# A decoder layer whose opening gets an order of its own, with its weights loaded in parts

### What does this kernel compute?

```python
# x (8, 256, 128), context (8, 512, 128), float32; 16 heads of 8 in the cross-attention; 8 experts of 352
x = layernorm(x + self_attention(x))            # one head of 128: softmax(q k^T / sqrt(8)) v, then Wo
x = layernorm(x + cross_attention(x, context))  # q from x; k, v from the context; 16 heads
x = layernorm(x + experts(x))                   # argmax router; silu(x gate^T) * (x up^T), down
```

### What was edited?

- The steps of rounds -2 and -1 leave the common loop and run in lists of their own (OPENING for TensorE with the bank of each step, DVE_OPENING for VectorE; ScalarE and GpSimd have the same steps written out). k2 and v2 of element 0 stand beside the first self-attention's qk1 and s1; the second self-attention's qk1 and s1 stand inside the first's chain; p1T, v1, y1, x1T of the second follow q2.
- A third bank, Z, in the idle psO, holds the second qk1. xTb gets two buffers, each with its semaphore.
- The moves of k are issued ahead of q's store. Half of q's six reloads of the opening are issued by ScalarE's queue, the other half by SyncE's.
- gu is loaded in eight parts, one an expert. Of the now twelve background loads two are issued in each round, behind that round's reloads, where all were issued at the start of round 0 ahead of them. In the rounds the order of store, moves and reloads stays.

```diff
+OPENING = (("qk1", -2, "Y"), ("k2", -1, "X"), ("s1", -2, "Y"), ("v2", -1, "X"), ("qk1", -1, "Z"), ("p1T", -2, "X"), ("v1", -2, "Y"),
+           ("y1", -2, "X"), ("s1", -1, "Y"), ("x1T", -2, "X"), ("q2", -1, "X"), ("p1T", -1, "X"), ("v1", -1, "Y"), ("y1", -1, "X"),
+           ("nk", -1, "Y"), ("nq", -1, "X"), ("x1T", -1, "Y"))
+DVE_OPENING = (("k2", -1), ("s1", -2), ("v2", -1), ("p1T", -2), ("v1", -2), ("y1", -2), ("y1_statistics", -2), ("s1", -1), ("x1", -2),
+               ("x1T", -2), ("q2", -1), ("p1T", -1), ("v1", -1), ("y1", -1), ("y1_statistics", -1), ("nk", -1), ("nq", -1), ("x1", -1), ("x1T", -1))
...
-    xTb = sb("xTb", [P, S])
+    xTb = sb("xTb", [P, 2, S])
...
+    ps = {"X": psX, "Y": psY, "Z": psO[:, 2:4].rearrange("p g s -> p (g s)")}
...
+    def load_q(eng, i, q, halves):
+        eng.wait_ge(qd_in, QD_IN * (i + 2))
+        for first in range(0, ROWS, NP):
+            n = min(NP, ROWS - first)
+            for half in halves:
+                eng.dma_start(qst[16 * first + half:16 * (first + n):2, q, half].rearrange("p u s -> p (u s)"),
+                              qd[0:n].rearrange("n (e h u) s -> h (n e) (u s)", h=2, u=U)[half]).then_inc(qst_in, 16)
...
-        for i in range(-2, B + 1):
+        for i in range(B + 1):
...
+        def load_background():
+            for dst, src in itertools.islice(background, 2):
+                sp.dma_start(dst, src).then_inc(w["background_in"], 16)
...
         load_x(0)
+        load_ctx(0)
         load_rows(0)
-        load_ctx(0)
+        load_x(1)
+        sp.wait_ge(xb_ready, 1)
+        load_rows(1)
+        move_k(-1, 0)
+        sp.wait_ge(*filled_by("v2", -1))
+        load_ctx(1)
+        load_next_x(-2)
+        store_q(-1)
+        sp.wait_ge(qst_cleared, 1)
+        load_q(sp, -1, 0, (0,))
+        sp.wait_ge(xb_ready, 2)
+        load_rows(2)
+        load_next_x(-1)
...
-            if i == 0:
-                sp.wait_ge(w["empty_ready"], 2)
-                for dst, src in w["background"]:
-                    sp.dma_start(dst, src).then_inc(w["background_in"], 16)
...
             if "k2" in steps:
                 q = 1 - p
+                sp.wait_ge(qst_in, QST_IN * (i + 1))
+                store_q(i)
                 if i >= 1:
                     sp.wait_ge(scores_done, CH * i)
+                move_k(i, q)
+                load_q(sp, i, q, (0, 1))
+                sp.wait_ge(*filled_by("v2", i))
                 if i + 2 < B:
                     load_ctx(i + 2)
                 load_next_x(i)
+                sp.wait_ge(w["empty_ready"], 2)
+                load_background()
...
+        for name, i, _ in OPENING:
+            step(name, i, i % 2)
+        pe.wait_ge(vaug_cleared, 2)
+        scores(0, 0, 0)
         rounds(pe, one)
...
+        projected(-2)
+        act.wait_ge(wvo_done, 1)
+        nc.scalar.activation(wvo[:].rearrange("p n d -> p (n d)"), psO[:, 0, 0:2 * D], ACT.Identity).then_inc(wvo_ready, 1)
+        exponentials(-2)
+        projected(-1)
+        exponentials(-1)
+        act.wait_ge(qst_cleared, 1)
+        load_q(act, -1, 0, (1,))
         rounds(act, one)
...
+        rows_and_bias(-2)
+        pieces_of_k(-1)
+        square_of_k(-1)
+        root1(-2)
+        x1_and_bias(-2)
+        rows_and_bias(-1)
+        pieces_of_q(-1)
+        square_of_q(-1)
+        root1(-1)
+        x1_and_bias(-1)
         rounds(pool, one)
...
-        w["background"] = [(w["gu"][:], gate_up)]
+        w["background"] = [(w["gu"][:, e], gate_up[:, e]) for e in range(NE)]
```

More of the change, by code:

```diff
@@ L1 @@
+import itertools
 from contextlib import ExitStack
@@ L57, in fill_numbers @@
 def fill_numbers(B):
-    at, count = {}, {"X": 0, "Y": 0}
-    for i in range(-2, B + 1):
[L61 to L65, removed]
+    at, bank_of, count = {}, {}, {"X": 0, "Y": 0, "Z": 0}
+    rounds = [(step, i, bank) for i in range(B + 1) for step, bank in ORDER if step in parts(i, B)]
+    for step, i, bank in OPENING + tuple(rounds):
+        count[bank] += 1
+        at[step, i], bank_of[step, i] = count[bank], bank
+    return at, bank_of
 def wait_apart(eng, w, sem, count):
@@ L179, in attention @@
     x_t = io["x"].rearrange("b (t p) d -> b p t d", p=P)
-    at = fill_numbers(B)
-    def number(step, i, back=0):
-        return at[step, i - back]
+    at, bank_of = fill_numbers(B)
     def x1T_of(b):
@@ L249, in attention, with filled_by, taken_from @@
     psY = ctx.enter_context(nc.psum_tensor("psY", [P, 512], F32))
[L250 to L254, removed]
+    ps = {"X": psX, "Y": psY, "Z": psO[:, 2:4].rearrange("p g s -> p (g s)")}
+    filled = {bank: sem(bank + "_filled") for bank in ps}
+    taken = {bank: sem(bank + "_taken") for bank in ps}
+    def filled_by(step, i):
+        return filled[bank_of[step, i]], at[step, i]
+    def taken_from(step, i):
+        return taken[bank_of[step, i]], at[step, i]
+    xT_in = [sem("xT_in0"), sem("xT_in1")]
+    xrow_in, ctx_in = sem("xrow_in"), sem("ctx_in")
     xb_ready, rstd1_ready, x1b_ready, rstd2_ready = (
@@ L267, in attention @@
     qmid_ready, kmid_ready, qlow_ready, klow_ready = (sem(n) for n in ("qmid_ready", "kmid_ready", "qlow_ready", "klow_ready"))
-    w["banks_taken"] = [(taken[bank], max(n for (step, _), n in at.items() if BANK[step] == bank)) for bank in ("X", "Y")]
+    w["banks_taken"] = [(taken[bank], max(n for (step, i), n in at.items() if bank_of[step, i] == bank)) for bank in ("X", "Y")]
     o_out, att_in, aT_ready = sem("outputs_out"), sem("outputs_in"), sem("aT_ready")
@@ L292, in _, with load_next_x, store_q, move_k @@
             sp.dma_start(dst, src).then_inc(w["first_in"], 16)
-        load_x = lambda b: sp.dma_start(xTb[:], io["xT"][:, bass.ds(b * S, S)]).then_inc(xT_in, 16)
+        load_x = lambda b: sp.dma_start(xTb[:, b % 2], io["xT"][:, bass.ds(b * S, S)]).then_inc(xT_in[b % 2], 16)
         load_rows = lambda b: sp.dma_start(xrow[:], x_t[bass.ds(b, 1)].rearrange("b p t d -> p (b t) d")).then_inc(xrow_in, 16)
         load_ctx = lambda b: sp.dma_start(ctxb[:], io["ctxT"][:, bass.ds(b * SC, SC)]).then_inc(ctx_in, 16)
+        def load_next_x(i):
+            if i + 4 < B:
+                sp.wait_ge(*filled_by("v1", i))
+                load_x(i + 4)
+        def store_q(i):
+            sp.wait_ge(qlow_ready, i + 2)
+            sp.dma_start(qd.rearrange("n p s -> p n s"), qsplit[:]).then_inc(qd_in, 16)
+        def move_k(i, q):
+            sp.wait_ge(klow_ready, i + 2)
+            for n, (_, piece) in enumerate(PIECES_OF_ROWS):
+                sp.dma_start(kst[16 * n:16 * n + 16, q], ksplit[:, piece]).then_inc(kst_in, 16)
+        def load_background():
+            for dst, src in itertools.islice(background, 2):
+                sp.dma_start(dst, src).then_inc(w["background_in"], 16)
+        background = iter(w["background"])
         load_x(0)
+        load_ctx(0)
         load_rows(0)
-        load_ctx(0)
[L300 to L303, removed]
+        load_x(1)
[11 more added lines that the diff above has]
+        load_next_x(-1)
         def one(i, p, steps):
@@ L327, in one @@
                     sp.dma_start(oT[:, n], rows.rearrange("e g j s -> (e g) j s")).then_inc(att_in, 16)
-            if i == -2:
-                load_next_x(i)
             if "k2" in steps:
                 q = 1 - p
[L332 to L335, removed]
+                sp.wait_ge(qst_in, QST_IN * (i + 1))
+                store_q(i)
                 if i >= 1:
                     sp.wait_ge(scores_done, CH * i)
[L338 to L348, removed]
+                move_k(i, q)
+                load_q(sp, i, q, (0, 1))
+                sp.wait_ge(*filled_by("v2", i))
                 if i + 2 < B:
-                    sp.wait_ge(filled[BANK["v2"]], number("v2", i))
                     load_ctx(i + 2)
                 load_next_x(i)
+                sp.wait_ge(w["empty_ready"], 2)
+                load_background()
         rounds(sp, one)
@@ L372, in step @@
             turn = turn_columns if beside_scores else nc.tensor.transpose
-            bank = ps[BANK[name]]
-            fill = number(name, i)
+            bank = ps[bank_of[name, i]]
+            fill = at[name, i]
             if fill > 1:
-                pe.wait_ge(taken[BANK[name]], fill - 1)
+                pe.wait_ge(taken[bank_of[name, i]], fill - 1)
             if name == "qk1":
-                pe.wait_ge(xT_in, 16 * (i + 3))
-                mm(bank[:, 0:S], w["wq1"], xTb[:])
-                last = mm(bank[:, S:2 * S], w["wk1"], xTb[:])
+                pe.wait_ge(xT_in[i % 2], 16 * ((i + 2) // 2 + 1))
+                mm(bank[:, 0:S], w["wq1"], xTb[:, i % 2])
+                last = mm(bank[:, S:2 * S], w["wk1"], xTb[:, i % 2])
             elif name == "v1":
@@ L384, in step @@
                 for n in range(QT):
-                    last = mm(bank[:, n * D:(n + 1) * D], xTb[:, n * P:(n + 1) * P], wvo[:, 0])
```

(98 more changed lines are left out.)

22 lines of the change are left out of this document (4 added, 18 removed).

### Where does the old version spend its time?

The page is one execution under the profiler, slowest core; times in us unless marked ns, Lnnn a source line. Parts: engine busy times, 40 slices in busy tenths (PEclk is TensorE's granted clock), DMA queues, the critical chain, the costliest instruction groups (busy, mean ns, idle before and its releaser), DMA issues.

```text
span 311.9 us, 10378 instructions
## 1 busy us (share of the span) xinstructions
PE 250.3 (80%) x4101; PEld 164.8 (53%) x4102; DVE 171.9 (55%) x527; ACT 169.8 (54%) x250; POOL 119.9 (38%) x162
## 2 busy tenths in 40 slices
PE   1547469969999999999999998997630699999950
PEld 1334326526666757656657654534320377787840
DVE  0245514426786786786675766615546057677660
ACT  1202027757787778777877877896310144444520
POOL 9025115015027228137236245110212017676773
PEclk9958659999999999999999999999955699999996
DMA  6001998864935946947828529430360223200000
GB/s 199 17 17 54 135 328 299 207 150 140 160 112 170 149 129 173 147 144 162 160 85 184 133 78 193 82 120 2 97 134 23 53 61 88 52 19 25 25 18 6
DMA packets 32980, 35.31 MB, mean 113 GB/s; under 512 B 3857, under 2 KB 29204, under 8 KB 32800
## 3 DMA queue, kind: packets, MB, share of 16 engines
q1 hardware_dynamic: 29792, 30.82, 41.8%
q0 software_dynamic: 1248, 2.14, 2.7%
q10 hardware_dynamic: 1888, 1.64, 1.8%
HBM read 17.13 MB, written 9.52 MB: 85 GB/s over the span
## 4 chain that ended last, share of the span: by engine, by line
PE 54%; issue 13%; DMA 10%; POOL 10%; DVE 6%; SPq 3%; ACT 3%; POOLq 0%; DVEq 0%; ACTq 0%
PE psO L358 16%; PE psS L358 15%; PE psX L358 10%; PE psY L358 10%; POOL out L1291 7%; DMA slots<-x2s,slot 2%; ACT p L509 2%; DMA oT<-outputs_and_sums 2%; DMA outputs_and_sums<-oS 2%; DMA xTb<-xT 2%; SPq L340 2%; DMA qst<-q_parts 1%; SPq L347 1%; DVE rden L671 1%; PE psG L1186 1%
## 5 line engine op out<-in xcount | busy, mean ns | idle before, releaser
L509 ACT ACTIVATE p<-psS 128x1024 f32<-128x1024 f32 x128 | 127.1, 1024 | 49.1 <-PE psS L358 48.2
L358 PE MATMUL psS<-qst,kst 128*32 128x512 bf16 x1024 | 80.1, 383 | 5.8 <-DMA qst<-q_parts 3.0
L358 PE MATMUL psO<-p,vaug 128*32 128x256 f32 x1024 | 80.3, 382 | 3.0 <-ACT p L509 1.8
L358 PEld LDWEIGHTS psS<-qst,kst 128*32 128x32 bf16 x1024 | 31.5, 97 | 28.8 <-issue 7.1
L358 PEld LDWEIGHTS psO<-p,vaug 128*32 128x32 f32 x1024 | 29.4, 109 | 25.6 <-ACT p L509 13.1
L1291 POOL DMA_INDIRECT out<-y,xs x23 | 23.8, 1037 | 5.1 <-issue 5.1
L770 POOL DMA_INDIRECT slots<-x2s,slot x16 | 16.3, 1018 | 23.6 <-DVE slot L118 20.3
L1156 DVE TENSOR_TENSOR hid<-silu,psU 128x352 f32<-128x352 f32 x23 | 12.0, 521 | 22.2 <-ACT silu L1258 22.2
L1287 POOL TENSOR_TENSOR rstd<-ve,half 128x1 f32<-128x1 f32 x23 | 13.0, 567 | 26.8 <-DVE ve L1173 26.6
L761 POOL TENSOR_TENSOR rstd<-ve,half 128x2 f32<-128x2 f32 x8 | 5.6, 705 | 42.8 <-DVE ve L567 42.8
L1258 ACT ACTIVATE silu<-psG 128x352 f32<-128x352 f32 x23 | 10.7, 464 | 19.6 <-PE psU L1186 19.6
(11 more groups left out here) (150 smaller groups left out, 421.2 us busy)
## 6 DMA issues: line engine op xcount, KB each, us to landing
kst<-ksplit SPq DMA_DIRECT2D x64, 128.0 KB, 4.4
outputs_and_sums<-oS SPq DMA_DIRECT2D x7, 512.0 KB, 2.6
qst<-q_parts SPq DMA_DIRECT2D x32, 96.0 KB
gu<-gate_up SPq DMA_DIRECT2D x1, 2816.0 KB, 11.0
ctxb<-ctxT SPq DMA_DIRECT2D x8, 256.0 KB, 3.5
oT<-outputs_and_sums SPq DMA_DIRECT2D x14, 128.0 KB
q_parts<-qsplit SPq DMA_DIRECT2D x8, 192.0 KB
xs<-slots SPq DMA_DIRECT2D x23, 66.0 KB, 1.8
```

Of the source, the lines that this page charges most:

```text
L358: return nc.tensor.matmul(out_, l, r, start=start, stop=stop, **k)
L509: nc.scalar.activation(p2[:, c % NP2, :], psS[:, c % 2, :], ACT.Exp, scale=SCALE, bias=-CEILING).then_inc(probs_ready, 1)
```

### How fast was the old version?

| | |
|---|---|
| median of 3 runs | 315.27 us (314.28 to 315.39) |
| the profiled execution's own time | 313.69 us |
| its span, first to last instruction | 311.9 us |
| mean granted TensorE clock | 0.919 of 2.4 GHz |
| busy: TensorE, VectorE, ScalarE, GpSimd | 250.3, 171.9, 169.8, 119.9 us |

### What did the forecast say?

TensorE was taken to bound the kernel once the cross-attention rounds run, waits the opening and first round; 315.27 - 5.1 (opening) - 2.8 (wait before round 1) = 307.4 us, range 304.8 to 311.0.

### Did it help?

The kernel now needs 3.5% less time.

The changed kernel takes 302.66 us (median of 4 runs, 301.13 to 304.83) against 314.77 us (median of 4, 312.7 to 315.39). The ratio is 0.9645, with a 95% interval of 0.9591 to 0.9698: faster by 3.5%, some 12 us where 7.9 were forecast, and outside the forecast range (304.8 to 311.0). The profiled execution of the changed kernel is the slowest of its four, 304.83 us.

The account below looks back on a forecast made before the run.

Parts of the forecast that it names:

- k's pieces and moves stood in q's way: Opening: 8.3 us between q's pieces ready and first q reload go to k's pieces and eight moves, issued ahead on one queue.
- this sum: Opening, q's pieces to first scores: q's store about 3 us, half of 3.8 us of reload issues, 3.5 us to landing.
- the work put into the gaps would delay the first self-attention: Opening: k2 costs 1.72 us, v2 and the second qk1 and s1 1.1 us; q's pieces ready near 29.2 us.
- the 2.8 us wait before round 1 would go: Round 0: TensorE's 2.8 us wait at 66.08 should go once two parts of weights follow each round's reloads.
- the way to a slower kernel: Round 0: TensorE stays at 1.2 GHz for most of it; with queue stalls in round 4 about 318 us; slower at 0.03.
- the two down parts in round 4: Round 4: down weights stall the queue again; together with TensorE at 1.2 GHz in round 0, about 318 us.

### Why the direction was right and the forecast gain too small

**The main cause of the outcome** is the order of the opening: the first cross-attention scores start at 33.74 us instead of 42.67. Two things had to hold for that, each shown by taking it back. With k2, v2 and the moves of k put back behind q2, and all else of the change kept, the first scores started at 42.38 us. With only qk1 and s1 of the second self-attention put back behind q2, they started at 38.39 us and the ratio to the kernel before was 0.9738 (0.9668 to 0.9808), where the whole change has 0.9645 (0.9591 to 0.9698), some 3 us less, though the intervals overlap a little. Of the 8.9 us, 7.8 lie between the pieces of q and the first scores (16.25 us before, 8.49 after) and 1.2 ahead of the pieces. A further 2.7 us come from the weights of the experts, which no longer delay the reloads for round 1.

**That k's pieces and moves stood in q's way: right.** Before, the pieces of q were ready at 26.42 us and their first reload was issued at 34.73, 8.31 us later; after, 2.15 us lie between. From the pieces of q to the first scores the prediction gave 8.4 us, and the trace has 8.49. That this sum came out is luck: the store of q took 2.05 us and not 3, the issues 2.1 and not 1.9, the last landing 4.11 and not 3.5, and 0.2 us of gaps were not in it. Nor did sharing the issues between two queues gain anything. With all six reloads on one queue, issuing took 3.8 us instead of 2.1, but the last landing followed after 2.32 us instead of 4.11, and the kernel's ratio was 0.9614 against 0.9645. Whether with two queues the reloads wait for their own transfer or for the next loads of x beside them stays open.

**That the work put into the gaps would delay the first self-attention: wrong, and this is the step that failed.** The prediction charged it with k2's 1.72 us and an estimated 1.1 us for v2 and the second qk1 and s1, and had the pieces of q ready at 29.2. They were ready at 25.25: 3.95 us earlier, which is all of the miss in the opening (8.9 us gained, 5.1 forecast) and most of the 4.7 us by which the kernel's median lies under the forecast; another 0.5 us is that the median of the kernel before came out at 314.77 us instead of 315.27. Counted from TensorE's first product, the 20.15 us up to the pieces of q became 18.33. Two things make up the difference:

- The added work met gaps. k2 held the engine 1.58 us, but it stands where TensorE had waited 0.98 us for ScalarE's copies of q and k. Up to the first product behind it, the added work cost 0.40 us, and VectorE's k pieces ahead of the row maximum 0.16. Charging a step's whole duration to a chain that has a gap at that place counts the gap twice.
- The added work made TensorE faster. The products of s1, identical in both kernels, lasted 634 ns each before and 379 after. The group with s1 (the products of the weights ahead of it and s1 itself) went from 2.95 to 1.48 us. y1 took 1.14 us instead of 2.09; the windows show the granted clock at 0.50 (1.2 GHz) there before, at 1.00 (2.4 GHz) now. Before, TensorE had idled 2.0 us behind s1, and the clock fell at about 15.9 us; now v2 and the second qk1 fill that gap, and it stays at 1.00 beyond y1.

That the rate comes from the filling, and not from the order, was shown with the kernel before and no step moved: products that nobody reads, put behind qk1, s1 and y1, brought the group with s1 to 2.04 us, y1 to 1.17 us and the pieces of q to 18.59 us after TensorE's first product. The gain over the whole time was too small to be resolved there (ratio 0.9969, 0.9916 to 1.0023). With k2 and v2 behind q2, but the second qk1 still behind s1, s1 was slow again and y1 fast, and the pieces of q came after 19.14 us.

So of the 3.95 us, about 2.4 are the rate (1.47 at s1's group, 0.95 at y1) and about 2.3 delay that was charged and did not happen (2.82 charged, 0.56 met), less 0.65 us by which the first data landed later (TensorE's first product at 6.92 us instead of 6.27; it is at 6.90 to 7.05 in all five executions with the changed loading order). The share of s1 is in part luck of this execution. In two more executions with the same opening, one with the weights loaded as before and one with all reloads on one queue, the clock rose later: most s1 products took over 630 ns, the group 2.66 and 2.68 us, and the pieces of q came 19.05 and 19.02 us after the first product. y1 took 1.14 us in all of them. Even so there was no delay where 2.8 us had been forecast, and the first scores came at 33.6 and 34.41 us.

The Trainium skill, TensorE: Matmul & The Clock Gate, What's actually happening, puts it as a default: "the default state is throttled, and activity releases the throttle". By that, filled gaps early in a kernel speed up what follows them; the 634 and 379 ns agree.

**That the 2.8 us wait before round 1 would go: right in place, cause and size.** The stretch from the first scores to the last product with v shrank from 179.0 to 176.4 us, and TensorE no longer waits for a reload in it. With the weights issued at the start of round 0 again, in the new order, the wait was 3.8 us and the stretch 181.5 us: by the traces the wait costs more with the short opening than the 2.8 us it cost with the old one. The kernel's ratio, 0.9700 (0.9618 to 0.9782), is too near the 0.9645 of the whole change to confirm the size.

**That TensorE might stay at 1.2 GHz in round 0 (the way to a slower kernel): it did not happen.** The first group of scores runs at 1.2 GHz before and after and takes 1.90 us in both, but the granted clock of the changed kernel is back at 1.00 by 38 us, some 4 us into the round; from 45 to 80 us it is 1.00 in the changed kernel, 0.98 before. Nor do the two down parts in round 4 stall anything: no wait of TensorE for a reload is left from 35 to 200 us.

**Outside the forecast:** the profiled execution after spends 2.7 us more behind the last product with v than that before. Of these, 2.1 lie between the first product with the experts' gate weights and the first with their down weights, 9.3 us instead of 7.2, as TensorE's clock came back to 1.00 later. In seven profiled executions this stretch took 7.2 us in two and 8.9 to 9.5 in five. The place of the weights does not decide it: with the weights at the start of round 0 it took 7.2, 7.2 and 9.1 us. But all four executions with the weights in parts are among the five, and seven are too few to tell whether the change makes the late return likelier; what brings it is open. The medians do not show the loss: they gain 12.1 us, and the two stretches ahead of this one 11.6.

### What carries over to other kernels?

Before charging moved work to a chain, look what the chain waits for at that very place, and whether the engine runs at its low rate there: work that fills a TensorE gap can be worth more than it costs. A DMA queue that issues in order should carry first what is needed first; one large load ahead of small urgent ones delays them already by its issue time (12.51 us for the down weights here), and in the traces here that cost 2.8 us with the long opening and 3.8 with the short. A second issuing queue need not bring a landing forward: compare the whole time from data ready to landing (8.35 us with two queues, 8.27 with one), not the issues. And a clock read from one execution is one draw: the same opening ran its s1 products at 379 ns in one and mostly at over 630 in two others.

### What was not expected of the hardware?

- The granted clock of the windows reads 1.00 for TensorE's first products (5 to 10 us), while they last as long as at 0.50: 634 ns for 256 columns of float32 (as at 23.0 us in the kernel before, at 0.50), 379 ns at the full rate. At the start of the kernel the durations tell the rate and the column does not.
- While the eight moves of k within SBUF run, 1 MB in all, with a context and an x load among them, the 16 DMA engines are full for about 7 us at only 118 to 131 GB/s (17 to 24 us in the changed kernel); the same engines reach 448 GB/s in the busiest 2 us of the kernel before's first 80. With the moves of k put back ahead of the reloads, the last of SyncE's reloads landed 5.55 us after its issue instead of 4.11.
- Issuing the three loads of the down weights took SyncE's queue 12.51 us in one kernel and 9.12 in another, with the same sizes in the same order.
